# Edge ranks counted per block beside the scatter, edge loads in block order in two pieces, and fp32 edge features once per row

### What is the reference?

```python
def block(x, src, dst, edge_attr, edge_weight):
    h = relu(layernorm(x));  x = x + segment_sum(exp(-edge_weight)[:, None] * h[dst], src)          # layer 0
    h = relu(layernorm(x));  x = x + relu(segment_mean(h[src], dst) @ W + b)                        # layer 1
    h = relu(layernorm(x));  e = segment_sum(edge_attr, src)                                        # layer 2
    x = x + relu(concat(h, e) @ W1 + b1) @ W2 + b2
    h = relu(layernorm(x))                                                                          # layer 3
    m = relu(concat(h[dst], edge_attr) @ W1a + b1a) @ W1b + b1b
    return x + relu(concat(h, segment_mean(m, src)) @ W2a + b2a) @ W2b + b2b
```

### What does the change do?

The ranking no longer loops over 25 keys with a mask, a scan and a predicated copy over all edges each. Beforehand, only the rows of each source tile are counted: 25 one-hot compares, summed by PE with a vector of ones. The key loop is kept for unsorted edges and runs a single turn otherwise. Within the block loop, DVE makes a block's one-hots of source tiles, scans them along each partition, and adds to a running count; four accumulating matmuls per half block give each edge's row for its own tile (a large constant marks it), and a maximum over tiles picks it out. `src`, `dst` and the weights are loaded in block order directly, in pieces of 112 and 13 partitions, so that positions and meta words no longer go through DRAM. A row holds its features as 64 fp32 words instead of 97 words of bf16 parts, so that it has 131 words instead of 164. The edge sums are formed transposed by fp32 matmuls into two halves of the output partitions, as are the sums of layer 0, and one addition takes both. The count of edges per source comes from the row sums of the count copy. In the scatter loop GpSimd waits for the block before after its fourth issue instead of after its eleventh. After layer 0 the halves are folded by a matmul with the identity written twice.

```diff
...
-EA_W = (3 * D + 2) // 2
+EA_W = D
...
+EDGE_PARTS = ((0, 112), (112, EP))
+NOT_MINE = 262144.0
+N_KEYS = NT * NT
+C0 = 5
+RANK_AT = (6 * D, 5 * D)
+KEY_HALVES = ((0, 12), (12, NT))
...
+        g["agg_02"] = sb("agg_02", [128, NT, 2, NP])
...
+                for to, of, there in ((src_i, g["src_in"], src_in), (dst_i, g["dst_in"], dst_in), (ew, g["ew_in"], ew_in)):
+                    for p0, p1 in EDGE_PARTS:
+                        sp.dma_start(to[p0:p1, :, :], by_block(of)[p0:p1, :, :]).then_inc(there, 16)
+                for j in range(SUB):
+                    for p0, p1 in EDGE_PARTS:
+                        sp.dma_start(g["ea"][j][p0:p1], g["ea_v"][p0:p1, j, :, :]).then_inc(g["ea_there"][j], 16)
...
-                sp.dma_start(g["meta_b"][:], g["meta_line"].rearrange("(n i c) w -> i n c w", i=EP, c=CHUNK)).then_inc(meta_in, 16)
...
-                by_block = g["pos_line"].rearrange("(n i c) -> i n c", i=EP, c=CHUNK)
-                sp.dma_start(g["pos_b"][:, 0:SIX, :], by_block[:, 0:SIX, :]).then_inc(pos_in0, 16)
-                sp.dma_start(g["pos_b"][:, SIX:NB, :], by_block[:, SIX:NB, :]).then_inc(pos_in1, 16)
...
+                dve.wait_ge(line_in, 80)
+                link(nc.vector.tensor_tensor(not_up[:], line_i[:], nxt_i[:], ALU.is_gt))
+                link(nc.vector.tensor_reduce(viol[:], not_up[:], AX.X, ALU.max))
...
+                def tile_of(node_i, tile_f):
+                    link(nc.vector.tensor_scalar(tmp[:], node_i[:].rearrange("p n c -> p (n c)"), -float(NP // 2), 1.0 / NP, ALU.add, ALU.mult))
+                    link(nc.vector.tensor_scalar(tmp[:], tmp[:], MAGIC, None, ALU.add))
+                    link(nc.vector.tensor_scalar(tile_f, in_blocks(tmp), -MAGIC, None, ALU.add))
+                dve.wait_ge(src_in, 32)
+                tile_of(src_i, q_of)
+                for st in range(HIST_STEPS):
+                    at_least(dve, hots_added, st - 1)
+                    nc.vector.tensor_tensor(hot_q[st % 2][:], q16[:, st, :].unsqueeze(1).to_broadcast([EP, NT, PITCH]),
+                                            keys36[:], ALU.is_equal).then_inc(hots, 1)
...
+                dve.wait_ge(dst_in, 32)
+                tile_of(dst_i, in_blocks(p_f))
...
+                link(nc.vector.scalar_tensor_tensor(in_blocks(key16), q_of, float(NT), in_blocks(p_f), ALU.mult, ALU.add))
+                nc.vector.scalar_tensor_tensor(meta_b[:, :, :, M_KEY], in_blocks(p_f), float(STEP), in_blocks(src_c), ALU.mult, ALU.add)
+                nc.vector.tensor_copy(p_of, in_blocks(p_f))
...
+                dve.wait_ge(hots_added, HIST_STEPS)
+                for half, (k0, k1) in enumerate(KEY_HALVES):
+                    of = ps_tot[0:1, half, 0:(k1 - k0) * PITCH].rearrange("o (k b t) -> o k b t", b=HB, t=SLOTS)[:, :, :, 0:CHUNK]
+                    link(nc.vector.tensor_reduce(rows_of_tile[:, k0:k1], of, AX.XY, ALU.add))
+                link(nc.vector.tensor_tensor_scan(first_row[:], g["ones_f"][0:1, 0:NT], rows_of_tile[:], float(WIN - 1), ALU.mult, ALU.add))
+                link(nc.vector.tensor_tensor(first_row[:], first_row[:], rows_of_tile[:], ALU.subtract))
+                link(nc.vector.scalar_tensor_tensor(so_far[0][0:1, :], keys[0:1, 0:NT], float(WIN), first_row[:], ALU.mult, ALU.add))
...
+                    nc.vector.tensor_scalar(mask[:], key16[:], keys[:, bass.ds(k, 1)], 0.0, ALU.is_equal,
+                                            ALU.add, accum_out=tot[:]).then_inc(tot_there, 1)
+                    dve.wait_ge(off_there, k + 1)
+                    nc.vector.tensor_tensor(off[:], run[:], ps_off[:, 0:1], ALU.add).then_inc(keyed, 1)
+                    dve.wait_ge(keyed, k * 4 + 1)
+                    nc.vector.tensor_tensor(run[:], run[:], ps_off[:, 1:2], ALU.add).then_inc(keyed, 1)
+                    nc.vector.tensor_tensor_scan(scan[:], ones_w[:], mask[:], off[:], ALU.mult, ALU.add).then_inc(keyed, 1)
+                    dve.wait_ge(keyed, k * 4 + 3)
+                    alone(dve, g)
+                    nc.vector.copy_predicated(taken[:], mask[:].bitcast(U16), scan[:]).then_inc(keyed, 1)
+                    dve.wait_ge(keyed, k * 4 + 4)
...
+                link(nc.vector.scalar_tensor_tensor(given[:], q_of, float(WIN), in_blocks(taken), ALU.mult, ALU.add))
+                nc.vector.tensor_scalar(run[:], in_order[:], -NOT_MINE, None, ALU.mult).then_inc(keyed, 1)
+                link(nc.vector.tensor_scalar(given[:], given[:], flag[:], None, ALU.mult))
+                link(nc.vector.tensor_scalar(given[:], given[:], run[:], None, ALU.add))
...
-                with dve.Fori(0, key_steps) as k:
...
-                nc.vector.scalar_tensor_tensor(pos_i[:], q_f[:], float(WIN), tmp[:], ALU.mult, ALU.add).then_inc(pos_ready, 1)
...
+                for st in range(HIST_STEPS):
+                    pe.wait_ge(hots, st + 1)
+                    for half, (k0, k1) in enumerate(KEY_HALVES):
+                        last = nc.tensor.matmul(ps_tot[0:1, half, 0:(k1 - k0) * PITCH], ones_w[:, 0:1],
+                                                hot_q[st % 2][:, k0:k1, :].rearrange("p k c -> p (k c)"),
+                                                start=st == 0, stop=st == HIST_STEPS - 1)
+                    last.then_inc(hots_added, 1)
...
                             rowbuf[j][:, t, :], None).then_inc(moved[j], 16)
-                    if follows:
-                        pool.wait_ge(moved[j - 1], (it if j == 0 else it + 1) * (16 * CHUNK))
-                        pool.sem_inc(landed, 1)
+                        if follows and t == 3:
+                            pool.wait_ge(moved[j - 1], (it if j == 0 else it + 1) * (16 * CHUNK))
+                            pool.sem_inc(landed, 1)
                 for j in range(SUB):
                     block_out(0, j, j > 0)
...
                         act.wait_ge(moved[j], turn * (16 * CHUNK))
-                    nc.scalar.activation(parts(j, 0), ea[j][:], ACT.Copy).then_inc(hi_done, 1)
+                    nc.scalar.activation(row_f32(j, 0, EA_W), ea[j][:], ACT.Copy).then_inc(ea_put, 1)
...
+                def rank(b, j):
+                    nc.vector.tensor_tensor(of_tile[j][:], q16[:].rearrange("p s (b t) -> p (s b) t", b=HB)[:, bass.ds(b, 1), :]
+                                            .to_broadcast([EP, NT, SLOTS]), g["key_slots"][:], ALU.is_equal).then_inc(tiles_known, 1)
+                    dve.wait_ge(tiles_known, b + 1)
+                    nc.vector.tensor_tensor_scan(within[j][:].rearrange("p k c -> p (k c)"), g["resets"][:].rearrange("p k c -> p (k c)"),
+                                                 of_tile[j][:].rearrange("p k c -> p (k c)"), 0.0, ALU.mult, ALU.add).then_inc(within_known, 1)
+                    dve.wait_ge(within_known, b + 1)
+                    nc.vector.tensor_tensor(so_far[(j + 1) % SUB][:], so_far[j][:], within[j][:, :, CHUNK - 1], ALU.add).then_inc(counted_in, 1)
+                def rank_next(b, j, turn):
+                    if isinstance(b, int) and b == NB - 1:
+                        return
+                    dve.wait_ge(counted_in, b + 1)
+                    rank(b + 1, (j + 1) % SUB)
                 def project(b, j, turn):
                     dve.wait_ge(q_done, b + 1)
-                    for c, (t0, t1) in enumerate(((0, 6), (6, CHUNK))):
-                        last = nc.vector.tensor_scalar(
-                            rowbuf[j][:].bitcast(F32)[:, t0:t1, EA_W + META:ROW],
+                    for c, (t0, t1, r0, r1) in enumerate(((0, 6, 0, C0), (6, CHUNK, C0, CHUNK))):
+                        nc.vector.tensor_scalar(
+                            row_f32(j, ROW0, ROW)[:, t0:t1, :],
                             ps_x[0:EP, c, 0:(t1 - t0) * D].rearrange("p (t d) -> p t d", d=D), -1.0, None, ALU.mult)
-                    last.then_inc(row_done, 1)
+                        of = ps_x[0:EP, c, RANK_AT[c]:RANK_AT[c] + NT * (r1 - r0)].rearrange("p (k t) -> p t k", k=NT)
+                        nc.vector.tensor_reduce(best[j][:, r0:r1], of, AX.X, ALU.max).then_inc(best_known, 1)
+                    dve.wait_ge(best_known, b * 2 + 2)
+                    nc.vector.scalar_tensor_tensor(posbuf[j][:], best[j][:], in_order[:],
+                                                   given[:, bass.ds(b, 1), :].rearrange("p o c -> p (o c)"),
+                                                   ALU.mult, ALU.add).then_inc(row_done, 1)
...
-                    nc.vector.tensor_copy(counts[:, f % 2, q - BATCHES[f][0], :, 0:NP],
-                                          ps_mat[slot3(q)][:, 1, 0:2 * NP].rearrange("p (w c) -> p w c", w=2)).then_inc(counted, 1)
+                    nc.vector.tensor_scalar(counts[:, f % 2, q - BATCHES[f][0], :, 0:NP],
+                                            ps_mat[slot3(q)][:, 1, 0:2 * NP].rearrange("p (w c) -> p w c", w=2), 1.0, 0.0, ALU.mult,
```

(92 more changed lines are left out.)

331 lines of the change are left out of this document (123 added, 208 removed).

### Where does the old version spend its time?

The page is one execution under the profiler, slowest core; times in us unless marked ns, Lnnn a source line. Parts: engine busy times, 40 slices in busy tenths (PEclk is TensorE's granted clock), DMA queues, the critical chain, the costliest instruction groups (busy, mean ns, idle before and its releaser), DMA issues. The chain is left out here.

```text
span 2181.3 us, 52102 instructions
## 1 busy us (share of the span) xinstructions
PE 1598.0 (73%) x15773; PEld 1303.5 (60%) x15773; DVE 1358.6 (62%) x3448; ACT 1067.0 (49%) x2695; POOL 1148.9 (53%) x1010
## 2 busy tenths in 40 slices
PE   0018448686867768786868687869978879999996
PEld 0007446565656656575656575657758657777774
DVE  7976637465655646564646465645553768888881
ACT  0002136565655646565656565757710246666652
POOL 0008888888888888888888888860010012222220
PEclk9555569999989899898999899989979579999996
DMA  2213365555464555555645555454264089999990
GB/s 83 45 14 82 108 178 149 153 154 153 147 180 145 162 146 153 152 155 149 179 141 166 149 153 151 140 148 129 84 255 154 0 260 330 323 334 321 330 302 17
DMA packets 306787, 358.49 MB, mean 164 GB/s; under 512 B 102862, under 2 KB 253646, under 8 KB 304913
## 3 DMA queue, kind: packets, MB, share of 16 engines
q1 hardware_dynamic: 209764, 205.76, 30.5%
q0 software_dynamic: 73200, 86.13, 15.1%
q10 hardware_dynamic: 23737, 65.56, 8.3%
HBM read 260.44 MB, written 95.95 MB: 163 GB/s over the span
## 5 line engine op out<-in xcount | busy, mean ns | idle before, releaser
L675 POOL DMA_INDIRECT sorted_rows<-rowbuf,posbuf x825 | 1045.7, 1267 | 412.1 <-issue 406.3
L737 ACT ACTIVATE weighted<-one_hots,window 128x125 f32<-128x125 bf16 x1300 | 421.8, 397 | 467.8 <-DVE one_hots L1108 467.0
L987 PE MATMUL ps_mat<-by_src,weighted 128*125 128x125 f32 x2600 | 377.0, 290 | 297.8 <-ACT by_src L739 297.4
L987 PEld LDWEIGHTS ps_mat<-by_src,weighted 128*125 128x125 f32 x2600 | 323.9, 196 | 336.5 <-ACT by_src L739 205.1
L1622 ACT ACTIVATE by_src<-src_hot 128x500 f32<-128x500 bf16 x325 | 216.2, 673 | 143.3 <-PE ps_msg_t L1598 98.5
L1648 POOL DMA_DIRECT2D window<-sorted_rows x150 | 82.0, 547 | 333.3 <-PE ps_msg_t L1598 186.8
L892 DVE CAST counts<-ps_mat 128x250 bf16<-128x250 f32 x325 | 135.7, 418 | 146.7 <-ACT mat L722 146.7
L1108 DVE TENSOR_TENSOR one_hots<-iota,keys_of_windows 128x1000 bf16<-128x1000 f16 x325 | 217.9, 671 | 3.4
L790 DVE TENSOR_SCALAR rowbuf<-ps_x 125x384 f32<-125x384 f32 (+1 forms) x150 | 71.6, 519 | 228.0 <-PE ps_x L937 228.0
L1598 PE MATMUL ps_msg_t<-by_src,msg 128*64 128x125 f32 x2600 | 211.2, 283 | 0.4 <-DVE msg L1566 0.4
L971 PE MATMUL ps_sums<-mat,h_now 125*64 125x125 f32 x1250 | 210.5, 290 | 0.0
(11 more groups left out here) (243 smaller groups left out, 2034.5 us busy)
## 6 DMA issues: line engine op xcount, KB each, us to landing
window<-sorted_rows SPq DMA_DIRECT2D x650, 132.0 KB
window<-sorted_rows SPq DMA_DIRECT2D x500, 114.0 KB, 4.8
key_row<-key_rows ACTq DMA_DIRECT2D x77, 384.0 KB, 5.9
ea<-in_edge_attr_dram SPq DMA_DIRECT2D x75, 343.8 KB
count_ring<-counts SPq DMA_DIRECT2D x12, 1600.0 KB, 9.2
window<-sorted_rows POOLq DMA_DIRECT2D x150, 114.0 KB, 4.8
counts<-counts ACTq DMA_DIRECT2D x39, 384.0 KB
key_row<-key_rows ACTq DMA_DIRECT2D x26, 512.0 KB, 6.2
```

The lines of the kernel that those rows point to most:

```text
L675: nc.gpsimd.indirect_dma_start(g["rows"], bass.IndirectOffsetOnAxis(ap=posbuf[j][:, t:t + 1], axis=0), rowbuf[j][:, t, :], None).then_inc( ...
L737: nc.scalar.activation(weighted[:, q % RING, t, :], hot[:, q % RING, OF_DST, 0:NP, t], ACT.Copy, scale=window[:, f % 2, i, t // 2, t % 2, ...
L987: nc.tensor.matmul(ps_mat[slot3(q)][0:NP, 0, w * NP:(w + 1) * NP], weighted[:, q % RING, 2 * w + j, :], by_src[:, q % RING, 2 * w + j, :], ...
```

### What were the times without the change?

| what | value |
|---|---|
| median of 3 runs (lowest to highest) | 2190.06 us (2183.25 to 2196.69) |
| the profiled execution, its span | 2182.95 us, 2181.3 us |
| PE busy | 1598.0 us (73%) |
| DVE busy | 1358.6 us (62%) |
| ACT busy | 1067.0 us (49%) |
| POOL busy | 1148.9 us (53%) |
| DMA | 358.49 MB, mean 164 GB/s |

### What was predicted before the run?

Up to the scatter's end GpSimd's indirect writes were taken to bound the kernel. A net 68 us from the earlier first write, 10 from steps, 4 from the fold and 4 from messages gave 86 us: 2,104 us, range 2,055 to 2,150.

### Faster or slower?

The kernel now needs 4.1% less time.

The changed kernel takes 2098.04 us (median of four, 2091.05 to 2104.58) against 2186.75 us for the kernel before (median of four, 2183.25 to 2196.69, timed in the same rounds). The ratio is 0.9587, with a 95% interval from 0.954 to 0.9634: 89 us faster. The profiled execution of the changed kernel took 2091.05 us and has a span of 2089.4 us; that of before has a span of 2181.3 us, so the two traces differ by 91.9 us.

A forecast was written before the change was run, and what follows sets the result against it.

The forecast's parts named there:

- The scatter is bound by GpSimd's issues, at 1.57 us each: Scatter: 825 indirect writes run without a break at 1.57 us per issue; shorter rows leave their number and this price unchanged.
- The first write at about 80 us: Ahead of the scatter: the new ranking lets the first indirect write start at about 80 us instead of 161.6.
- the alternative, 24 us paced by TensorE's sums at a low clock: Ranking's 25 counting compares: some 24 us instead of 16 if PE's sums at a cold clock pace them.
- 13 us given back while the histogram is built beside blocks 0 to 4: Scatter's blocks 0 to 4: rank matmuls stretch each block's chain beyond GpSimd's 17 us by about 3 us, costing 13 us.
- 10 us from the 50 steps after the scatter: Steps after the scatter, paced by PE: 4 and 8 records cost 0.97 us instead of 1.19, saving 10 us over 50 steps.
- 4 us from a fold without GpSimd: Fold after layer 0: it leaves GpSimd, saving about 4 us.
- 4 us from fewer bytes in the message stage: Message stage, PE-bound (365 of 400 us): fewer bytes bring about 4 us.
- The strongest way to a slower kernel: Scatter: waiting after four issues stalls GpSimd; writes landing 2 us later cost 148 us, about 2,252 us; slower had chance 0.04.

### Why was the prediction right on the outcome, and where its terms were off?

**The main cause.** The kernel became 89 us faster because the first indirect write starts at 62.5 us instead of 161.6 us, 99.1 us earlier. GpSimd's 825 writes run from there almost without a break, and the rest of the kernel hangs on their end. With the first write put back to 164.2 us by idle turns of the key loop, and all else of the change kept, the kernel took 2197.3 us, 0.36% above the kernel before (interval 0.08% to 0.64%). The gain is the earlier start, less a few us that the rest of the change takes and gives.

That the forecast gain of 86 us came within 3 us of the 89 measured is in part luck: the first write came 17.5 us earlier than forecast, and the writes' stretch, the steps behind it and the fold together came out 14.5 us worse than forecast.

**The scatter is bound by GpSimd's issues, at 1.57 us each, and shorter rows do not change that.** The price came out as said: from first to last write 1311.7 us over 825 issues, 1.59 us. Padding the rows to their old length left the mean issue at 1,229 ns and the time within the noise (2090.4 against 2098.0 us, with overlapping intervals). But the price is made of other parts than before. The issue itself fell from 1,267 to 1,229 ns, and the waits for a block's positions rose to 56.6 us. To keep the old price as one number was right only because these two nearly cancel.

**The first write at about 80 us.** The direction was right, the size too small: 62.5 us. The counting compares took 16.5 us for the 16 forecast. DVE's 0.63 us per compare (13.24 us for the last 21) sets their pace; the alternative, 24 us paced by TensorE's sums at a low clock, did not occur: in the first 35 us of the changed kernel the granted clock was 1.00, the upper level of 2.4 GHz. The estimate's excess of 17.5 us lay in the work around the compares: it takes 18.0 us to the first compare, 16.3 us from the last compare to the end of the one key turn and its merge, and 11.6 us from there to the first write. The estimate lumped these parts together instead of adding them row by row.

**13 us given back while the histogram is built beside blocks 0 to 4.** The stretch of the writes grew by 16.1 us (11.5 to 13.5 us in the traces of three later kernels that keep this work), near the forecast, but for another reason. Beside the histogram GpSimd waited only 8.4 us for positions; 45.1 us of such waits lie far behind it, spread over 28 blocks between 300 and 1360 us. The step of the prediction that failed is that the writes go on without a break behind the histogram. Before, the positions were ready ahead of the loop, and the steps beside the scatter waited 145 us for windows; that slack is down to 5 us, and a block's positions now come out of matmuls and 1.75 us of DVE work that queue behind the steps on both engines. With the edge-sum matmuls left out, TensorE lighter by 0.6 us per step, the waits for positions fell to 16.4 us and the stretch shrank by 39.3 us; this shows that GpSimd's waits follow TensorE's load. That the added rank matmuls are what raised it is read from the code and not from a run. The cheaper issues (31.8 us) paid for most of the 47.9 us by which GpSimd's idle time grew.

**10 us from the 50 steps after the scatter.** They brought 4.8 us. The term that was off is the price per step of the sums of layer 0 and of the edges, forecast at 0.97 us in place of 1.19. One step of the kernel before, and then one of the changed kernel (sums, the matmuls behind them, the next sums):

```profile
1555.98 0.43 PE L971 MATMUL ps_sums<-mat,h_now 125*64 125x125 f32 x2
...
1556.92 1.06 PE L987 MATMUL ps_mat<-by_src,weighted 128*125 128x125 f32 x8
...
1558.37 0.43 PE L971 MATMUL ps_sums<-mat,h_now 125*64 125x125 f32 x2
```

```profile
1373.62 0.43 PE L990 MATMUL ps_sums<-mat,h_now 125*64 125x125 f32 x4
...
1374.41 1.14 PE L1005 MATMUL ps_mat<-by_src,weighted 128*125 128x125 f32 x8
...
1375.94 0.43 PE L990 MATMUL ps_sums<-mat,h_now 125*64 125x125 f32 x4
```

The sums hold TensorE for 0.79 instead of 0.94 us, and 0.08 us of that are lost again up to the next sums (1.53 instead of 1.45), so that a step's pitch fell from 2.39 to 2.32 us: some 3.5 us over 50 steps. Over the whole kernel the eight records of the edge sums cost 0.084 us each, near the forecast from the message sums (0.081); the four of layer 0 cost 0.124 us each. The forecast also left out that groups of steps wait for their windows: DVE waited 18.0 us for them here before and 16.5 us after. With the edge sums left out, undisturbed steps came every 2.01 us, and the part still gained only 2.3 us, while these waits rose to 21.8 us.

**4 us from a fold without GpSimd.** It cost 2.2 us instead. A saving of the kind forecast can be seen, by an overlap that no run separates. Of the two copies that build a doubled identity at this place in the kernel before, the second took 3.31 us, while an addition of GpSimd ran from 1592.98 us for 3.31 us:

```profile
1592.84 0.19 DVE L1787 COPY identity_twice<-ident 64x64 f32<-64x64 f32 x1
1593.04 3.31 DVE L1788 COPY identity_twice<-ident 64x64 f32<-64x64 f32 x1
```

In the changed kernel both copies stand in the block loop and take 0.19 us each. The step that failed is that nothing would come in place of GpSimd's work: the additions of the fold wait for the fp32 matmuls that move the halves (2.4 and 2.7 us), as these two rows of the changed kernel show, and a sum of the counts (0.8 us) was added to DVE.

```profile
1508.87 0.69 DVE L1810 TENSOR_TENSOR x<-x,l_out 125x512 f32<-125x512 f32 x1 [2.44 <-PE l_out L1763]
1512.22 0.94 DVE L1810 TENSOR_TENSOR x<-x,l_out 125x512 f32<-125x512 f32 x2 [2.67 <-PE l_out L1763]
```

**4 us from fewer bytes in the message stage.** The rest of the kernel behind the fold is 6.3 us shorter. That the bytes did it is not shown: with rows of the old length the same part took 567 instead of 558 us in one trace, but with short rows it took 572 and 573 us in two others, and the medians do not tell short rows from long ones.

**The strongest way to a slower kernel, 148 us from the wait after four issues.** It did not occur. The waits of GpSimd for its own writes are 2.8 us in all, and with the wait behind the eleventh issue again the kernel took 2093.9 us, the same within its interval.

### What carries over to other kernels?

Work ahead of the first instruction of a saturated engine is worth its full time: here 101.7 us of delay put back cost 99.3 us. Work moved from there into the loop is free only as long as the loop's other engines wait for the saturated one, so read that slack (here 145 us of waits for windows) before moving it, and expect waits on the moved path once it is used up. Price a stage by its parts and not by one figure per issue, since two changes of 30 to 50 us can hide in an unchanged sum.

### What did the runs show of the hardware?

An indirect write of 125 rows costs GpSimd 1,229 ns whether a row has 131 or 164 words, and 0.30 us pass between two that need not wait.

The cheaper issues have a pattern. Of the 825 issues 145 took over 1.25 us before, and 106 after. Of the 145, 89 overlap one of the three DVE instructions of 704 elements per partition that split the rows into bf16 parts: 85 of the 122 issues beside the last of the three were long, 43 of 87 and 40 of 100 beside the others, and 1 of 101 beside evictions that read PSUM. The changed kernel has none of the three; 99 of its 106 long issues lie beside the one-hot compares of the steps, which both kernels have. In the Trainium skill, GPSIMD Engine Reference, section "Key points", GpSimd shares its SBUF interfaces with VectorE and contends with DVE instructions in a 2-port mode or with two SBUF inputs. The traces agree with it, by this overlap alone; no run put the three instructions back, so the cause of the 31.8 us is not shown beyond that the row length is not it.

The old load of the meta words, of 125 partitions, kept the DMA engines at a share of 0.37, while the loads in pieces of 112 and 13 partitions in the first 35 us show a share above 1:

```profile
64.00:86.00 22.00, 0.00 (x0) 0.00 (x0) 21.59 (x21) 0.00 (x0) 0.00 (x0) 0.50 0.37 61
```

```profile
0.00:35.00 35.00, 14.96 (x52) 2.76 (x52) 26.59 (x64) 2.62 (x2) 0.22 (x5) 1.00 1.14 107
```

The first is a stretch of the kernel before, the second of the kernel after, with the columns of the stretches above. The Trainium skill, DMA: Bandwidth & Descriptors, says in the section "Why a DMA increments its semaphore by 16 and not by 1" that a DMA is spread over the largest number up to 16 of engines that divides the outer dimension of both its sides, which is 5 for 125 partitions and 16 for 112. The traces agree in the direction and not in the number: a share of 0.37 is 5.9 of 16 engines, and from 70 to 86 us, where nothing else moves, it is 0.41, 6.6 of 16. The share adds up the times of packets and can pass 1, so it does not count engines. Up to the first write DVE's timeline of after has one wait for a load, that of the order test until 9.44 us.

Matmuls that write two halves of the output partitions cost 0.084 us per 125-column fp32 record with eight in a row and 0.124 us with four, busy time of the group over its records in the whole kernel; four that write one half, before, cost 0.168 us each (210.5 us over 1,250). In the trace of after the records for the two halves start in pairs: in the last steps two of layer 0 at 1491.02 us, and two at 1491.17 and 1491.18.
